# First attention layer of a small language model: four turns of a loop over pairs of batches become one straight program of two offset streams

## The chip, the cores and the metric

The kernel runs on one core of a Trainium2 chip. The time is device time in microseconds (us) of one execution. A core has five engines that work side by side, each through its own instructions in a fixed order: TensorE (PE in the profile, its weight loads PEld), VectorE (DVE), ScalarE (ACT), GpSimd (POOL) and SyncE (SP), which here only starts DMA transfers. They wait for each other by semaphores: an instruction that waits holds up everything behind it on its engine.

## The reference, cut to what matters

Eight batches of 512 tokens with 256 features pass an embedding, two layers (each an attention and a second block) and come out as rows. Only the attention of the first layer is touched. For each batch it computes:

```python
w = _layernorm(h)                                     # 512 x 256, 16 heads of 16
local = _sliding_window_attention(w)                  # 7 windows of 128 tokens, stride 64; softmax(w w^T / 4) w
glob  = _compressed_global_attention(w, gm, conv_w, conv_b)   # 64 keys by a convolution of stride 4, 64 learned ones
bc    = _information_broadcast(w)                     # roll-and-add, as products with a circulant matrix
gate  = sigmoid(concat(local, glob) @ mix_w + mix_b)
mixed = gate * local + (1 - gate) * glob + bc
h     = h + mixed @ out_w + out_b
x1    = _layernorm(h)                                 # for the next block, which also needs
s     = x1 @ routing_tokens                           # the scores of a router
```

## The kernel before, in words

`layer0_attention` (from L164) first loads tables and weights. Then the loop `with nc.Fori(0, B // STREAMS) as pair` makes four turns. In each turn two batches are worked on by two streams, 0 and 1, that have tiles and semaphores of their own (`H[k]`, `PSA[k]`, `sig[k]`; a tile's name ends in `_0` or `_1`). Every engine has a generator `program(k)` that yields a stage number before each piece of work, and `side_by_side` issues the pieces of both streams by stage number. Both streams have the same numbers, so each piece of stream 0 is followed by the same piece of stream 1. After each turn a barrier of all engines, a clearing of all semaphores and the jump back follow; the next two batches are loaded only then.

The pieces of one batch, in the names that the prediction uses:

- preparation: the load of `h` (L311), layer norm with `Sqrt` on ACT (L511), transposes and a convolution for the compressed keys (L589, L597), the circulant products (L608, two halves of eight), the keys split into three bf16 parts (L525 on ACT, L378 to L380 on DVE), then for eight half tiles the transposes (L638, L647), their copies (L521 on ACT, L385 on DVE) and the products whose maximum bounds the softmax (L628, reduced on DVE at L404)
- the negatives of the maxima (L429 to L433 on DVE, turned at L657 on PE and copied at L539 on ACT)
- units: 7 windows and 4 global tiles, each in two half steps, so 22 half steps: scores on PE (L675, or L677 and L678), `Exp` on ACT (L545), values on PE (L700); after every second one the outputs are copied (L440), turned (L713) and scaled (L447 to L453) on DVE
- gates: four tiles, each with transposes (L734), the gate product (L743), `Sigmoid` on ACT (L560), mixing on DVE (L479 to L481), a transpose (L756), the output product (L765) and the sum into `h` (L486, L487)
- tail: layer norm with `Sqrt` (L570), transposes and copies (L773, L574), the router's product (L778, L501), and the stores of `h`, `x1` and `s` (L325, L328, L331), for all of which SP waits at the end

The scores of a half step overwrite `psA`, which the exponential of the half step before reads, so within one stream scores and exponentials alternate. A function on ACT that lies in another table than the one before has a table load (`ACT_TABLE_LOAD`) ahead of it; copies need none.

Of the kernel before, what the change touches and what calls it, by code (L numbers as in the profile page):

```python
# [17 lines left out]
BF16 = mybir.dt.bfloat16  # L18
# [4 lines left out]
P = 128  # L23
# [139 lines left out]

def layer0_attention(nc, d):  # L164
# [9 lines left out]
    with Scope(nc) as s:  # L174
# [69 lines left out]

        class Signals:
# [12 lines left out]
        sig = [Signals(k) for k in range(STREAMS)]  # L258

# [34 lines left out]
        units = [("window", w) for w in range(NWIN)] + [("global", j) for j in range(NT)]  # L294
        NH2 = 2 * len(units)
# [6 lines left out]
        SCORE = GATES + 4 * NT + 2  # L302

        with nc.Fori(0, B // STREAMS) as pair:
            with nc.Block() as block:
                @block.sync
                def _(sp):
                    def program(k):
                        w, b = sig[k], pair * STREAMS + k
                        yield 0  # L310
                        sp.dma_start(H[k][:, :, :], rows(d["h0"], b)).then_inc(w.h_in, 16)  # L311
                        yield CONV

                        sp.wait_ge(w.xn_ready, NT)
                        xp, xs = XP[k], XS[k]
                        sp.dma_start(xs[0:64, :, :], xp[64:128, 0:NT - 1].rearrange("p t h s -> p t (h s)")).then_inc(w.xs_in, 16)
                        sp.dma_start(xs[64:128, :, :], xp[0:64, 1:NT].rearrange("p t h s -> p t (h s)")).then_inc(w.xs_in, 16)
                        yield UNIT + 2 * NWIN

                        sp.wait_ge(w.lo_ready, NWIN // 2)  # L320
                        sp.dma_start(LS[k][64:128, 0:NT - 1, :], LO[k][0:64, :, :]).then_inc(w.ls_in, 16)
                        sp.dma_start(LS[k][0:64, 1:NT, :], LO[k][64:128, :, :]).then_inc(w.ls_in, 16)
                        yield SCORE
                        sp.wait_ge(w.h_ready, NT)
                        sp.dma_start(rows(d["h1"], b), H[k][:, :, :]).then_inc(w.h_out, 16)  # L325
                        yield SCORE + 1
                        sp.wait_ge(w.x1_ready, NT)
                        sp.dma_start(rows(d["x1"], b), LE[k][:, :, :]).then_inc(w.h_out, 16)  # L328
                        yield SCORE + 3
                        sp.wait_ge(w.sc_ready, 1)  # L330
                        sp.dma_start(d["s"][bass.ds(b, 1)].rearrange("a r t -> (a r) t"), SC[k]).then_inc(w.h_out, 16)  # L331
                        sp.wait_ge(w.h_out, 48)
                    side_by_side(program)

                @block.gpsimd
                def _(pool):
                    def program(k):
                        w, sb = sig[k], SB[k]
                        for j in range(NT):

                            yield TURN + 2 * j - 0.5
                            x = XP[k][:, j, :, 0:HD]
                            pool.wait_ge(w.xn_ready, NT)
                            if j:
                                pool.wait_ge(w.tb_psum, 2 * j)
                            nc.gpsimd.tensor_copy(sb[:, :, 0:4:3, :], x[:, :, None, :].to_broadcast([P, NH, 2, HD]))
                            nc.gpsimd.tensor_copy(sb[:, :, 5, :], x).then_inc(w.sb_hi, 1)
                    side_by_side(program)

                @block.vector  # L350
                def _(dve):
                    def program(k):
                        w = sig[k]
                        h, st, mv, sd, rstd, xp, gp, mx, rec = H[k], ST[k], MV[k], SD[k], RSTD[k], XP[k], GP[k], MX[k], REC[k]
                        le, lo, ls, gl, bc, z, gate, m = LE[k], LO[k], LS[k], GL[k], BC[k], Z[k], GATE[k], MIXED[k]
                        psA, psO, psX = PSA[k], PSO[k], PSX[k]
                        order = Chain(dve, w.dve_order)
                        yield 0

                        dve.wait_ge(w.h_in, 16)  # L360
                        norm_stats(dve, order, h, st, mv, w.mv_ready, NT)
                        yield 0.5
                        dve.wait_ge(w.sd_ready, 1)
                        order.step(nc.vector.reciprocal(rstd[:, :], sd[:, :]))
                        dve.wait_ge(w.mv_ready, 1)
                        for j in range(NT):
                            nc.vector.tensor_scalar(xp[:, j, :, 0:HD], h[:, j, :].rearrange("p (h d) -> p h d", d=HD),
                                                    mv[:, j, 0:1], rstd[:, j:j + 1], ALU.subtract, ALU.mult)\
                                .then_inc(w.xn_ready, 1)
# [18 lines left out]
                        def split_tokens(j):  # L388
# [3 lines left out]
                            if j:  # L392
                                dve.wait_ge(w.tb_psum, 2 * j)
# [2319 lines left out]
```

## Time and profile before

| | us |
|---|---|
| median of 3 runs | 4293.93 (4291.65 to 4299.22) |
| the profiled execution | 4300.37 |
| its span | 4298.5 |
| the four turns of the loop | 883.17 |

Over the whole span PE is busy 81%, DVE 41%, ACT 39% and POOL 8%; the mean granted TensorE clock is 0.911 of full speed (2.4 GHz). The loop is a fifth of the span. Rows of the timeline give start, duration, engine, line, operation and tiles; a row with x4 stands for four such instructions that follow each other closely. In brackets stands the idle time of the engine ahead of it and what ended it.

### The profile page before, as it was taken

The numbers are of one execution on the slowest core, as the hardware profiler recorded it, in microseconds if no ns is written. First come the engines' busy times: TensorE is split into PE (matmuls) and PEld (weight loads), VectorE is DVE, ScalarE is ACT, GpSimd is POOL, SyncE is SP. The second block draws the span as 40 slices with busy tenths as digits, with TensorE's granted clock in tenths as the row PEclk, the third lists the DMA queues.
The fourth block names the chain that finished last, engine by engine and source line by source line (L and its number), as shares of the span: only waits on it lengthen the run. The fifth ranks groups of instructions, "written<-read, shape, count | busy, mean of one in ns | idle before, by whom it ended". The sixth has DMA issues, their size and how long they took to land. (4 is left out here: it accounts for less than half of the span.)

```text
span 4298.5 us, 61812 instructions
## 1 busy us (share of the span) xinstructions
PE 3487.2 (81%) x23398; PEld 2321.1 (54%) x23398; DVE 1749.3 (41%) x4965; ACT 1670.4 (39%) x3923; POOL 357.6 (8%) x368
## 2 busy tenths in 40 slices
PE   2878787878999999979999999968888783498990
PEld 2656565655666666655655555535444451265660
DVE  2646464645666667724444444433122221000002
ACT  0525253535666665534554444432322221121220
POOL 3000000002111111100000000000000003200005
PEclk9888888888999999989999999989999896698995
DMA  6010101012112112130000000010000002222116
GB/s 214 9 39 9 39 9 39 2 56 68 49 50 50 49 50 50 46 111 15 13 23 24 24 25 24 19 56 13 17 20 10 30 10 66 67 81 81 40 50 166
DMA packets 159482, 194.80 MB, mean 45 GB/s; under 512 B 28073, under 2 KB 131532, under 8 KB 158064
## 3 DMA queue, kind: packets, MB, share of 16 engines
q1 hardware_dynamic: 151536, 176.31, 13.5%
q0 software_dynamic: 7680, 14.75, 1.3%
q8 instruction: 191, 3.13, 0.3%
q14 instruction: 75, 0.61, 0.1%
HBM read 98.16 MB, written 59.02 MB: 37 GB/s over the span
## 5 line engine op out<-in xcount | busy, mean ns | idle before, releaser
L1237 ACT ACTIVATE E<-sm,nm 128x256 f32<-128x256 f32 (+1 forms) x512 | 240.2, 472 | 279.6 <-DVE nm L1175 274.0
L2558 DVE TENSOR_TENSOR eo<-psO,b 128x256 f32<-128x256 f32 x64 | 27.2, 424 | 564.3 <-PE psO L2528 564.3
L1322 PE MATMUL psR<-zT,wqk 128*128 128x512 f32 x512 | 250.3, 613 | 0.1
L2517 PE MATMUL psA<-xT,w 128*128 128x512 f32 x512 | 228.1, 604 | 1.3 <-ACT xT L2539 1.3
L2528 PE MATMUL psO<-w,hT 128*128 128x256 f32 x1024 | 225.3, 381 | 1.6 <-ACT hT L2547 1.6
L2547 ACT ACTIVATE hT<-psA,b 128x512 f32<-128x512 f32 x128 | 88.0, 687 | 334.0 <-PE psA L2517 334.0
L545 ACT ACTIVATE E<-psA 128x1024 f32<-128x1024 f32 x176 | 179.7, 1023 | 91.6 <-PE psA L678 53.0
L2437 POOL DMA_INDIRECT disp_dram<-hx,put x64 | 62.9, 982 | 1810.9 <-DVE put L2415 1791.7
L2528 PEld LDWEIGHTS psO<-w,hT 128*128 128x128 f32 x1024 | 193.2, 190 | 30.8 <-ACT hT L2547 3.2
L1531 PE MATMUL psR<-uT,wkv 128*128 128x384 f32 x512 | 195.0, 505 | 0.8 <-ACT wkv L1691 0.8
L1175 DVE CUSTOM_DVE_ANT_0 sm<-psS,mask 128x256 f32<-128x256 f32 (+1 forms) x512 | 169.5, 387 | 44.7 <-PE psS L1339 27.4
L1537 PE MATMUL psR<-wkv,uT 128*128 128x512 f32 x384 | 184.0, 603 | 0.0
L1891 PE MATMUL psS<-kT,qT 64*64 64x129 f32 (+2 forms) x1536 | 117.9, 409 | 66.4 <-issue 52.3
L1355 PE MATMUL psO<-eT,v 128*64 128x128 f32 x1792 | 129.5, 284 | 46.7 <-ACT eT L1254 46.4
L2517 PEld LDWEIGHTS psA<-xT,w 128*128 128x128 f32 x512 | 99.2, 194 | 121.1 <-issue 118.2
L1858 ACT ACTIVATE E<-psS,nm 128x129 f32<-128x129 f32 (+1 forms) x256 | 104.3, 420 | 137.6 <-DVE nm L1803 137.6
L1339 PE MATMUL psS<-qk 64*128 64x256 f32 (+1 forms) x1024 | 133.8, 381 | 21.2 <-DMA qk<-rot 18.8
L1355 PEld LDWEIGHTS psO<-eT,v 128*64 128x64 f32 x1792 | 99.5, 139 | 85.1 <-issue 80.8
L1186 DVE TENSOR_TENSOR E<-E,rr 128x1024 f32<-128x1024 f32 (+1 forms) x128 | 139.7, 1091 | 4.4
L1122 POOL TENSOR_TENSOR rot<-prod 128x512 f32<-128x512 f32 x64 | 81.5, 1274 | 681.7 <-DVEq L1152 681.7
L1254 ACT COPY eT<-psT 128x512 f32<-128x512 f32 (+1 forms) x256 | 123.0, 532 | 31.7 <-PE psT L1369 26.1
L1339 PEld LDWEIGHTS psS<-qk 64*128 64x128 f32 x1024 | 84.4, 190 | 93.5 <-issue 59.1
(359 smaller groups left out, 7153.4 us busy)
## 6 DMA issues: line engine op xcount, KB each, us to landing
qk<-rot SPq DMA_DIRECT2D x512, 64.0 KB, 2.0
w<-ew_dram SPq DMA_DIRECT2D x16, 1024.0 KB, 9.4
h<-h_dram SPq DMA_DIRECT2D x24, 512.0 KB, 5.3
disp_dram<-blank SPq DMA_DIRECT2D x4, 2048.0 KB, 15.3
x<-x_dram SPq DMA_DIRECT2D x16, 512.0 KB, 4.3
xd<-disp_dram SPq DMA_DIRECT2D x8, 1024.0 KB, 5.5
eo_dram<-eo SPq DMA_DIRECT2D x8, 1024.0 KB, 6.7
h_dram<-h_emb SPq DMA_DIRECT2D x8, 512.0 KB, 5.7
```

Of the source, the lines that this page charges most:

```text
L545: nc.scalar.activation(EX[k][:, i % 2, :], psA[:, :, :].rearrange("p q n -> p (q n)"), ACT.Exp, scale=HD ** -0.5).then_inc(w.exp_done, 1)
L1175: last = nc.vector.tensor_tensor_reduce(sm[:, k, q, 2 * P - w:], psS[:, q % 2, c0 + 2 * P - w:c0 + 2 * P], mask[:, 2 * P - w:], 1.0, -NEG, ...
L1186: nc.vector.tensor_tensor(e, e, rr[:, k, :, None].to_broadcast([P, 4, w]), ALU.mult).then_inc(en_ready, 1)
L1237: last = nc.scalar.activation(E[:, k, q, 2 * P - w:], sm[:, k, q, 2 * P - w:], ACT.Exp, bias=nm[:, k, q:q + 1], scale=-1.0, accum_out=rs[: ...
L1254: nc.scalar.copy(eT[:, i % 2, 2 * half:2 * half + 2, a:, :], psT[:, half, :].rearrange("p (h c q) -> p h c q", h=2, q=P)[:, :, a:, :]).the ...
L1322: last = nc.tensor.matmul(ps, w, zT[:, b % 2, c, :], start=(c == 0), stop=(c == 1))
L1339: last = nc.tensor.matmul(psS[:, q % 2, c0:c0 + w], qk[r, u % 2, 0, q // 2, P * n:P * n + P], qk[r, u % 2, 1, q // 2, k0:k0 + w], start=Tr ...
L1355: last = nc.tensor.matmul(psO[r:r + FD, P * half:P * half + P], v[:, u % 2, n - 1 + c, FD * q:FD * q + FD], eT[:, i % 2, q, c, :], start=( ...
L1531: last = nc.tensor.matmul(ps[:, 0:CTX], wkv[:, g, c, P * hp:P * hp + P], uT[:, c, :], start=(c == 0), stop=(c == 1))
L1537: last = nc.tensor.matmul(ps, uT[:, c, P * t:P * t + P], wkv[:, g, c, INNER + 512 * n:INNER + 512 * n + 512], start=(c == 0), stop=(c == 1))
L2517: last = nc.tensor.matmul(psA[:, n % 4, :], w1[:, k % 2, c, P * n:P * n + P], xT[:, i % 2, c, :], start=(c == 0), stop=(c == 1))
L2528: last = nc.tensor.matmul(psO[:, q % 2, 0:C], hT[:, i % 2, n, P * t:P * t + P], w2[:, k % 2, n, :], start=(n == 0), stop=(n == HC - 1))
```

## The change

The loop is gone. Each engine has a generator `batch(k, turn)`, stream k runs its four batches in a row, and `merge_streams` issues the pieces of both streams by a planned time. `when` turns a stage number into that time by a table, in which a batch takes 180 and stream 1 stands 90 behind stream 0. Semaphores are no longer cleared between batches; each wait adds what the batches before have counted (`Past`). Before the load of a stream's next batch SP waits for the three stores of its last one. There is no barrier between batches. The work of a batch is the same, and the rest of the kernel is unchanged.

```diff
+def merge_streams(batch, when):
+    def stream(k):
+        for i in range(B // STREAMS):
+            for stage in batch(k, i):
+                yield when(k, i, stage)
+    running = {k: stream(k) for k in range(STREAMS)}
+    due = {k: (next(running[k]), k) for k in running}
+    while due:
+        k = min(due, key=due.get)
...
+        PERIOD = 180
+        TIMES = ((0, 0), (SHIFT, 80), (GATES, 135), (SCORE + 4, PERIOD))
+        def when(k, i, stage):
+            for (s0, t0), (s1, t1) in zip(TIMES, TIMES[1:]):
+                if stage <= s1:
+                    return PERIOD * i + PERIOD / 2 * k + t0 + (t1 - t0) * (stage - s0) / (s1 - s0)
-        with nc.Fori(0, B // STREAMS) as pair:
-            with nc.Block() as block:
-                    def program(k):
-                        w, b = sig[k], pair * STREAMS + k
-                        yield 0
-                        sp.dma_start(H[k][:, :, :], rows(d["h0"], b)).then_inc(w.h_in, 16)
+        with nc.Block() as block:
+                def batch(k, turn):
+                    w, past, b = sig[k], Past(turn), turn * STREAMS + k
+                    yield 0
+                    if turn:
+                        sp.wait_ge(w.h_out, past.h_out)
+                    sp.dma_start(H[k][:, :, :], rows(d["h0"], b)).then_inc(w.h_in, 16)
...
-                        act.wait_ge(w.mv_ready, 1)
+                    act.wait_ge(w.mv_ready, past.mv_ready + 1)
...
-                    side_by_side(program)
-            s.clear([x for w in sig for x in w.all])
+                merge_streams(batch, when)
```

In these listings a name in brackets is the semaphore that the instruction waits for; its last digit is the stream. First ScalarE, from the last piece of the gates to the end of a turn, before:

```order
L560 ACTIVATE E_1<-E_1 128x256 [waits mixed_ready_1_1,z_ready_1_1]
L567 COPY E_0<-psX_0 128x256 [waits y_psum_1_0,mixT_psum_1_0]
L567 COPY E_1<-psX_1 128x256 [waits y_psum_1_1,mixT_psum_1_1]
L570 ACT_TABLE_LOAD
L570 ACTIVATE sd_0<-mv_0,eps 128x4 [waits mv_ready_1_0]
L570 ACTIVATE sd_1<-mv_1,eps 128x4 [waits mv_ready_1_1]
L574 COPY xT_0<-psX_0 128x512 [waits x1t_psum_1_0]
L574 COPY xT_1<-psX_1 128x512 [waits x1t_psum_1_1]
```

Now ScalarE at the place where stream 1 ends its first batch and stream 0 begins the units of its second:

```order
L617 COPY E_1<-psX_1 128x256 [waits y_psum_1_1,mixT_psum_1_1]
L589 COPY ngT<-psX_0 128x512 [waits ng_psum_1_0]
L620 ACT_TABLE_LOAD
L620 ACTIVATE sd_1<-mv_1,eps 128x4 [waits mv_ready_1_1]
L595 ACT_TABLE_LOAD
L595 ACTIVATE E_0<-psA_0 128x1024 [waits s_done_1_0] x2
L624 COPY xT_1<-psX_1 128x512 [waits x1t_psum_1_1] x2
L595 ACTIVATE E_0<-psA_0 128x1024 [waits pv_done_1_0,s_done_1_0] x2
L561 ACT_TABLE_LOAD
L561 ACTIVATE sd_1<-mv_1,eps 128x4 [waits mv_ready_1_1]
L595 ACT_TABLE_LOAD [waits pv_done_1_0]
L595 ACTIVATE E_0<-psA_0 128x1024 [waits s_done_1_0]
```

The square roots of stream 1 (`sd_1`, L620 for the tail, L561 for its next batch) stand among the exponentials of stream 0 (L595), each with a table load ahead and one behind. In the stage there are 39 table loads now; the loop had 4 in each of its four turns.

Then VectorE at the end of a turn, before:

```order
L497 TENSOR_SCALAR le<-h1t,mv_1,rstd_1 128x256 [waits mv_ready_1_1,dve_order_1_1]
L497 TENSOR_SCALAR le<-h1t,mv_1,rstd_1 128x256 x3
L501 COPY E_0<-psO_0 4x512 [waits sc_psum_1_0]
L501 COPY E_1<-psO_1 4x512 [waits sc_psum_1_1]
L305 UNCONDITIONAL_BRANCH
L304 REGISTER_ALU [waits barrier_Pool_Activation_PE_DVE_SP_release]
```

And VectorE now, where stream 0 ends its first batch and stream 1 is in its first units (`sa` is the copy of the unit's outputs, L490; `rec_1` its scaling):

```order
L490 COPY sa<-psO_1 128x512 [waits pv_done_1_1]
L551 COPY E_0<-psO_0 4x512 [waits sc_psum_1_0]
L497 RECIPROCAL rec_1<-psX_1 128x16 [waits ov_turned_1_1]
L499 TENSOR_SCALAR rec_1<-rec_1,wgt 128x16 [waits dve_order_1_1]
L503 TENSOR_TENSOR le<-psX_1,rec_1 128x256 [waits dve_order_1_1]
L854 BN_STATS st_0<-h1t 128x6 [waits h_in_1_0]
L854 BN_STATS st_0<-h1t 128x6 x3
L857 BN_AGGR mv_0<-st_0 128x2 [waits dve_order_1_0]
L857 BN_AGGR mv_0<-st_0 128x2 x3
L490 COPY sa<-psO_1 128x512 [waits ov_turned_1_1,pv_done_1_1]
L414 RECIPROCAL rstd_0<-sd_0 128x4 [waits sd_ready_1_0]
```

The statistics of stream 0's next batch (L854), which wait for its load, stand between the first and the second unit of stream 1.

## Rows read from the trace of the kernel before

**Rows 1.** The page's first line.

```profile
span 4298.5 us, 61812 instructions
```

**Rows 2.** Stretches by turn: length, busy time of each engine, granted clock, DMA share, GB/s.

```profile
292.27:513.81 221.54, 170.77 (x1968) 137.47 (x1968) 121.24 (x286) 94.54 (x117) 8.72 (x16) 0.85 0.08 23
...
sum 883.17, PE 681.10 PEld 548.72 DVE 484.70 ACT 379.44 POOL 34.69; mean PE 170.28 PEld 137.18 DVE 121.17 ACT 94.86 POOL 8.67
```

**Rows 3.** The second turn by part, same columns.

```profile
292.27:302.23 9.96, 0.00 (x1) 0.00 (x1) 5.07 (x22) 1.73 (x4) 0.00 (x0) 0.50 0.37 111
302.23:333.00 30.77, 26.32 (x137) 21.76 (x138) 9.15 (x21) 8.71 (x11) 1.99 (x4) 0.89 0.11 28
333.00:378.50 45.50, 31.40 (x393) 28.40 (x394) 41.77 (x79) 20.80 (x23) 6.74 (x12) 0.80 0.00 1
378.50:451.50 73.00, 71.09 (x1276) 56.41 (x1274) 35.02 (x81) 46.79 (x46) 0.00 (x0) 0.95 0.05 13
451.50:496.60 45.10, 34.61 (x144) 27.43 (x142) 22.43 (x58) 13.15 (x26) 0.00 (x0) 0.85 0.00 1
496.60:513.81 17.21, 7.36 (x24) 3.46 (x24) 7.79 (x29) 3.36 (x7) 0.00 (x0) 0.76 0.36 122
```

**Rows 4.** Timeline between two turns.

```profile
286.76 2.02 SPq L331 DMA_DIRECT2D s_dram<-E  x2
...
291.50 1.28 ACT L511 ACT_TABLE_LOAD   x1 [6.87 <-PEq L78]
292.27 1.67 SPq L311 DMA_DIRECT2D h1t<-h_dram  x2
296.41 1.41 DVE L805 BATCH_NORM_STATS2 st<-h1t 128x6 f32<-128x256 f32 x4 [8.10 <-DMA h1t<-h_dram]
```

**Rows 5.** Timeline of VectorE in the tail of the second turn.

```profile
496.68 1.40 DVE L805 BATCH_NORM_STATS2 st<-h1t 128x6 f32<-128x256 f32 x4
...
507.80 0.68 DVE L501 COPY E<-psO 4x512 f32<-4x512 f32 x1 [4.62 <-PE psO L778]
```

**Rows 6.** Timeline of TensorE in the units.

```profile
388.02 0.62 PE L675 MATMUL psA<-bT,aT 96*128 96x128 bf16 x8
388.57 0.64 PE L700 MATMUL psO<-E,xs 128*32 128x128 f32 x16
389.14 0.66 PE L713 MATMUL psX<-ident,sa 128*128 128x128 f32 x4
389.64 0.61 PE L675 MATMUL psA<-bT,aT 96*128 96x128 bf16 x8
```

**Rows 7.** Timeline of ScalarE in the units, and at the global ones.

```profile
379.29 1.28 ACT L545 ACT_TABLE_LOAD   x1
380.59 1.94 ACT L545 ACTIVATE E<-psA 128x1024 f32<-128x1024 f32 x2
...
390.29 1.02 ACT L545 ACTIVATE E<-psA 128x1024 f32<-128x1024 f32 x1 [0.58 <-PE psA L675]
...
425.07 1.02 ACT L545 ACTIVATE E<-psA 128x1024 f32<-128x1024 f32 x1 [1.07 <-PE psA L678]
427.16 1.02 ACT L545 ACTIVATE E<-psA 128x1024 f32<-128x1024 f32 x1 [1.07 <-PE psA L678]
```

**Rows 8.** Timelines of TensorE, ScalarE and VectorE in the preparation.

```profile
305.16 8.24 PE L597 MATMUL psA<-convw,xT 128*64 128x256 f32 x32
313.33 7.17 PE L608 MATMUL psO<-xp,circ 128*128 128x256 f32 x32
310.43 0.85 ACT L525 CAST sa<-gp 128x768 bf16<-128x768 f32 x1 [4.58 <-DVE gp L373]
331.54 0.43 DVE L378 TENSOR_TENSOR r<-xp,sa 128x256 f32<-128x256 f32 x1 [2.45 <-ACT sa L533]
...
333.14 0.42 DVE L378 TENSOR_TENSOR r<-xp,sa 128x256 f32<-128x256 f32 x1
343.43 2.35 DVE L404 TENSOR_REDUCE mx<-psA 128x8 f32<-128x1024 f32 x2
345.70 1.27 DVE L385 COPY bT<-psO 96x1024 bf16<-96x1024 bf16 x2
```

**Rows 9.** Timelines of TensorE and VectorE in the gates.

```profile
452.62 3.72 PE L743 MATMUL psA<-mixw,E 128*128 128x256 f32 x16
460.16 5.31 PE L743 MATMUL psA<-mixw,E 128*128 128x256 f32 x16
465.30 1.89 PE L765 MATMUL psA<-outw,E 128*128 128x256 f32 x8
```

More of the change, by code:

```diff
@@ L161, in _ @@
                 sp.wait_ge(blanked, 64)
+def merge_streams(batch, when):
[7 more added lines that the diff above has]
+        k = min(due, key=due.get)
+        try:
+            due[k] = (next(running[k]), k)
+        except StopIteration:
+            del due[k]
 def layer0_attention(nc, d):
@@ L243, in layer0_attention @@
                  "y_psum", "h_ready", "x1_ready", "x1t_psum", "x1t_ready", "sc_psum", "sc_ready", "dve_order")
+        units = [("window", w) for w in range(NWIN)] + [("global", j) for j in range(NT)]
+        NH2 = 2 * len(units)
         class Signals:
@@ L258, in layer0_attention, with __init__ @@
         sig = [Signals(k) for k in range(STREAMS)]
+        class Past:
+            def __init__(self, n):
+                (self.h_in, self.h_out, self.sd_ready, self.mv_ready, self.xn_ready, self.xs_in, self.xc_ready, self.ct_psum,
+                 self.ct_ready, self.conv_done, self.gt_ready, self.sb_hi, self.hi_ready, self.sa_ready, self.sb_ready,
+                 self.ta_psum, self.ta_ready, self.tb_psum, self.tb_ready, self.ga_hi, self.ga_ready, self.s1_done,
+                 self.s1_used, self.neg_ready, self.ng_psum, self.ng_ready, self.bc_done, self.bc_used, self.s_done,
+                 self.exp_done, self.pv_done, self.ov_ready, self.ov_turned, self.o_used, self.lo_ready, self.ls_in, self.local_ready,
+                 self.cat_psum, self.cat_ready, self.z_psum, self.z_ready, self.gate_ready, self.mixed_ready,
+                 self.mixT_psum, self.mixT_ready, self.y_psum, self.h_ready, self.x1_ready, self.x1t_psum,
+                 self.x1t_ready, self.sc_psum, self.sc_ready) = [n * x for x in (
+                     16, 48, 2, 2, NT, 32, 1, 1,
+                     1, 1, 1, NT, NT, NT, NT,
+                     2 * NT + 2, 2 * NT + 2, 2 * NT, 2 * NT, 1, 1, 2 * NT,
+                     2 * NT, 1, 1, 1, 2, 2, NH2,
+                     NH2, NH2, len(units), len(units), len(units), NWIN // 2, 32, 1,
+                     NT, NT, NT, NT, NT, NT,
+                     NT, NT, NT, NT, NT, 2,
+                     2, 1, 1)]
         with nc.Block() as block:
@@ L292, in _ @@
                 nc.vector.tensor_copy(sel[:, :, :], EX[0][:, :, :].rearrange("p a (h k) -> p (a h) k", k=P))
-        units = [("window", w) for w in range(NWIN)] + [("global", j) for j in range(NT)]
-        NH2 = 2 * len(units)
         CONV, GTURN, TURN = 1, 4, 7
```

869 lines of the change are left out of this document (435 added, 434 removed).

## The prediction

> **What bounds the kernel now.** I read the page first: a span of 4298.5 us [rows 1], of which the four turns of the loop are 883.17 us [rows 2]. Nothing else moves, so only these count. A turn takes 221.5 us for two batches, 110.4 us a batch on the mean of four, with PE busy 171 us and DVE 121 us of it [rows 2]: no engine is full over the turn. Then I cut the turn into parts [rows 3]. The load and layer norm (10 us) and the tail (17 us) leave PE almost idle; in the transposes and maxima DVE is busy 41.8 of 45.5 us; in the units PE is busy 71 of 73 us at clock 0.95; the gates are a chain among three engines with PE busy 34.6 of 45.1 us. Parts with different bounds are what an offset can lay over each other. How much that brings depends on the order in which the pieces stand, because each engine goes through them in order, so I followed the new order once through a half period, with durations of the rows. H is the length of a half period: from the point where one stream has mixed its last gate tile to the same point of the other stream. One batch is finished in each H.
>
> **The floor.** PE's work of one batch at full clock: convolution 3.5 us (16 of the 32 rows of two batches, at the 0.22 us that the circulant's rows of the same shape take, 7.17 / 32, [rows 8]), circulant 7.2 us (2 halves of 7.17/2), units 34 us (half of the 73 us less its slow start and end), gates 13 us (four times 3.72/2 + 1.89/2 + some 0.6 us of transposes, [rows 9]), transposes and maxima 11 us, small pieces 3 us: 72 us. So H is at least 72 us, and what follows is waiting.
>
> **H, part by part**, with 0 at the last mixing of stream A, when stream B has its last maximum left:
>
> a. The change-over, until B's fifth exponential: 23.5 us. A's chain: the maximum and the negatives of B stand ahead on DVE (2.4 us), then A's last sum (to 3.3), its statistics (1.8 us with their second step, to 5.1), the root (to 5.5), the scaling (1.4 us, to 7.1), two rounds of transposes and copies that stand behind B's first scores and exponentials (to 11.4), the router's product (to 12.7) and its copy (0.7 us, to 13.5). The same chain in the loop, for two streams, ran from 496.68 to 508.5 [rows 5], 11.8 us; here it takes 10.2 from 3.3. Then the store of `s`: in the loop 4.7 us lie between the issue of the first of two such stores and the release of the barrier [rows 4], of which I take 2.3 us for one transfer. Only then does the load of A's next batch start, at 15.9, and it takes 4.14 us (292.27 to 296.41, [rows 4]), so to 20.0; statistics and root to 22.2; a table load of 1.30 us (379.29 to 380.59, [rows 7]) to 23.5. B's fifth exponential stands behind that root on ACT, and its second outputs behind those statistics on DVE, as the listings show. B alone would be there by 14.8 us. So 8.7 us of every half period are an open wait for a store and a load. In the loop the same store and load were also in the open, once for two batches.
>
> b. B's half steps 5 to 14, beside the preparation of A: 30.7 us. A half step takes PE 0.55 + 0.57 + half of 0.50 us = 1.37 us [rows 6] and its chain 1.61 us (scores to exponential 0.65, from 389.64 to 390.29; exponential to scores 0.96; [rows 6, 7]). PE's work here is 10 x 1.37 + 0.5 + 3.5 + 7.2 + 0.5 = 25.4 us. To this come 2 us since PE starts slow after an idle stretch (in [rows 3] the part with the load ran at granted clock 0.50, that is at 1.2 GHz, and convolutions right after it took 8.24 us where 32 equal products took 7.17 later, [rows 8]) and 3.3 us since the cast of the keys (0.85 us, [rows 8]) stands behind six exponentials on ACT, and DVE waits for it with the split, and PE's second circulant half for DVE.
>
> c. B's eight global half steps: 18.5 us. Their pitch is 2.09 us (425.07 to 427.16, [rows 7]), 16.8 us in all, and the first split of A's tokens costs 1.7 us.
>
> d. B's gates beside the rest of A's transposes and maxima: 37.1 us. To the first mixing 12.2 us, then rounds of 10.1, 9.0 and 5.8 us. DVE has in a round of two half tiles a split of 1.6 us (331.54 to 333.14), two maxima of 1.14 and two copies of 0.6 us [rows 8], 5.1 us, and 2.9 us of gate work; PE a gate product of 1.75 and an output product of 0.87 us at full clock (half of 3.72 and of 1.89, [rows 9]). In the loop the two gate chains took 45.1 us for two batches and the transposes and maxima 45.5 us [rows 3], so 45.3 us for one batch of both: here 8 us are gained.
>
> Sum: 23.5 + 30.7 + 18.5 + 37.1 = 109.8 us. PE was taken at full clock in d; in the loop the gates ran at 0.85 and the maxima at 0.80 [rows 3], and a gate product at low clock takes 5.31 us where it takes 3.72 [rows 9]. Granted clocks of 0.80 to 0.85 mean that 30 to 40% of that time was at the low level, which on 15 us of PE on the chain would be some 3 to 5 us; since PE has more to do beside it now, I add only 1.2 us: H = 111 us. At these sizes a half period is no shorter than a batch in the loop (110.4 us): the barrier (about 4 us a turn) and 8 us of d are gained, and the open wait, once a turn, is now once a batch, and blocks both streams.
>
> **The ends.** Before the first half period stream 0 prepares alone: 10 us for the load and norm, 17 us for convolution and circulant, 24 us for the maxima, 52 us with the rest. The first half period has no tail ahead: H - 9.8. Six full ones follow. In the last, stream 1 is alone: 7 us to its first exponential, 44 us of units, 29 of gates, 15 of tail, 95 us. With 3 us to the next part: 52 + (H - 9.8) + 6 H + 95 + 3 = 140 + 7 H. For H = 111 this is 917 us, 34 us more than 883.2. The break-even is H = 106.1. The profiled execution took 4300.37 us, so it would be 4334; it lies 6.4 us above the median of 4293.93, so I predict 4328 us.
>
> **Table loads.** There are 39 where there were 16. In a half period two lie on the chain of exponentials (one behind each root, 2.6 us, in the sum); the others run while ACT waits. The load at 379.29 is followed by an exponential after 1.30 us [rows 7]. The Trainium skill, "ScalarE: Activation LUTs", section "Rules for kernel authors", says to do all of one table set before switching, which speaks against this order. Its section "What ACT_TABLE_LOAD costs" adds a drain of 1.38 us to each switch; this trace has none there. By the page two such loads a half period would cost another 2 x 1.38 x 7 = 19 us, 4347 us (an estimate from that page).
>
> **Costs I can't read.** Straight code instead of a loop: at nothing, as PE was busy without a gap of fetching in the units [rows 3]; up to 1 us a batch if not. The store of `s`: 1.5 to 4.7 us [rows 4], a width of 22 us in the total. PE's clock in d, where some 15 us of PE lie on the chain: at full clock H is 109.8; slow for half of them 117.3, or 961 us; slow for all of them 125, or 1015 us.
>
> **Rivals.**
> 1. Faster: the change-over doesn't block. The place is B's second to fifth half step. If A's tail runs ahead of B's first exponentials, or B has less left before its units and comes to them later, the store and load lie beside B's work, and up to 8.7 us of each H go: H = 102.3, 140 + 716 = 856 us, 27 less than before, 4267 us. It decides from 4.9 us of the 8.7 on. For it: B's gate products and maxima can be late by themselves, and then the wait is paid once. Against it: both streams hang on the same orders, so what is late before the change-over moves A's tail too. With better overlap in d as well (DVE's 8 us a round, 32 + 1 us instead of 37.1) H = 98 and 4237 us.
> 2. Clearly slower: the streams wait for each other more than I followed, or PE stays at low clock for most of d. H = 117: 959 us, +76, 4370 us. For it: [rows 3] shows 0.80 and 0.85 in just these parts. Against it: PE has more work beside them now.
> 3. No change: H between 105 and 107.5, within 0.2% (8.6 us, about what a measurement of this kernel tells from none).
> 4. The offset isn't kept, and the streams drift into step: then H = 110.4 - 4/2 us without barriers, 140 + 7 x 108.4 = 899 us, 4310 us. Against it: the orders are fixed.
>
> **Chances.** My forecast with H of 108 to 114: 0.40. Rival 1: 0.31. Rival 2: 0.16. Rival 3: 0.10. Rival 4: 0.03. So faster 0.31, same 0.10, slower 0.59. The range goes from 4262 (H = 101.6) to 4375 us (H = 117.7); the forecast's own range is 4307 to 4349.
>
> **What would show it.** In the timeline of the changed kernel, ACT idle 6 to 9 us before the root of the next batch among the exponentials, released by DVE, and DVE idle until the load lands; a distance of about 111 us between loads of `h`; in b a wait of DVE on the cast; in d rounds of 10 us. I am wrong if loads of `h` stand less than 106 us apart, or if the exponentials run through the change-over without a gap.

## The result and the profile after

The changed kernel takes 4374.95 us (median of four runs, 4374.12 to 4375.74) where the kernel before takes 4294.77: a ratio of 1.0184, 95% interval 1.0168 to 1.0200. Forecast were 4328 us, so the sign was right and the size (34 us against 80) was not. The time lies at the very end of the stated range (4375), and only by luck: in the stage that was changed the loss was 98 us, more than the range had room for (H up to 117.7), and a part of the kernel that nobody touched gave some of it back. Of the four executions of `a_off20_early` below one ran at a granted clock of 0.64 and took 5564.5 us; its numbers are those of the other three.

The page of the changed kernel, answering to [rows 1]:

```profile
span 4373.9 us, 61672 instructions
...
q8 instruction: 140, 2.29, 0.2%
```

The span grew by 75.4 us. The changed stage, from its first load of `h` to the first load of the next stage, went from 883.2 to 981.2 us: 98.0 more. The rest of the kernel, in which nothing was changed, became 22.6 us *shorter*. Both numbers need explaining, and each hides a part of the other in the time of the kernel. (The profiled execution of the kernel before took 4300.37 us, 5.6 above its median, so a few of the 22.6 us can be chance.)

SyncE's timeline of the changed kernel, in extract, gives the half periods (start, duration, queue, line, transfer):

```profile
252.84 0.40 SPq L359 DMA_DIRECT2D h1t<-h_dram  x1
...
494.22 0.38 SPq L359 DMA_DIRECT2D h1t<-h_dram  x1
613.72 0.37 SPq L359 DMA_DIRECT2D h1t<-h_dram  x1
...
852.54 0.38 SPq L359 DMA_DIRECT2D h1t<-h_dram  x1
1051.84 0.40 SPq L1109 DMA_DIRECT2D x<-x_dram  x1
```

From 252.84, the first load that has to wait, to 852.54 there are five half periods: H = 119.9 us on the mean, where 111 was forecast and a batch took 110.4 before [rows 2].

The half period from 474.5 us (stream 0 mixes its last gate tile) to 594.0 (stream 1 does), cut as the prediction cut it into change-over, units, global units and gates; columns as in [rows 2]:

```profile
474.50:501.60 27.10, 14.27 (x130) 8.46 (x130) 11.99 (x39) 11.95 (x14) 0.00 (x0) 0.75 0.17 59
501.60:532.80 31.20, 27.52 (x296) 21.60 (x296) 8.88 (x23) 12.03 (x14) 0.96 (x2) 0.89 0.06 15
532.80:551.70 18.90, 17.93 (x314) 14.47 (x312) 9.71 (x22) 11.62 (x14) 1.55 (x2) 1.00 0.09 23
551.70:594.00 42.30, 29.70 (x247) 25.00 (x246) 29.88 (x61) 15.07 (x23) 2.59 (x4) 0.84 0.00 1
```

Against the forecast 23.5, 30.7, 18.5 and 37.1 us, two parts fit to half a microsecond and two are too long: the change-over by 3.6 and the gates by 5.2 us. They are the parts with the lowest granted clock. From last mixing to last mixing there are six half periods, and this is a middling one: the six take 117.7 to 121.0 us, of which the change-over 26.2 to 28.1, the units with the global ones 50.1 to 51.7 (50.1 in this one, 49.2 forecast) and the gates 38.5 to 42.8. Cut finer, the same view shows where TensorE's clock was at its low level (0.50 is 1.2 GHz throughout, 1.00 is 2.4 GHz throughout); the last four rows are the gates, from sigmoid to sigmoid and to the last mixing:

```profile
481.20:488.00 6.80, 4.97 (x42) 3.73 (x42) 0.30 (x1) 3.21 (x4) 0.00 (x0) 0.50 0.22 77
488.00:494.20 6.20, 6.20 (x57) 2.80 (x56) 1.76 (x4) 2.59 (x3) 0.00 (x0) 0.72 0.00 1
...
551.70:564.30 12.60, 9.00 (x77) 7.28 (x77) 7.67 (x16) 4.53 (x7) 0.00 (x0) 0.73 0.00 1
564.30:574.20 9.90, 7.25 (x78) 6.19 (x75) 7.33 (x15) 3.92 (x6) 1.97 (x3) 1.00 0.01 2
574.20:584.40 10.20, 7.30 (x38) 6.24 (x38) 6.78 (x17) 3.92 (x6) 0.62 (x2) 0.67 0.00 0
584.40:594.00 9.60, 6.14 (x60) 5.29 (x58) 8.10 (x17) 2.70 (x5) 0.00 (x0) 1.00 0.00 0
```

What that does to single operations stands in TensorE's timeline: the transposes of the tail, the router's product (L828), and the gate product (L793) of tiles 0, 1 and 2:

```profile
486.12 1.09 PE L823 MATMUL psX<-ident,le 128*128 128x128 f32 x4 [0.77 <-ACT xT L624]
...
488.85 3.18 PE L828 MATMUL psO<-xT,rt 128*4 128x512 f32 x4
...
560.56 3.24 PE L793 MATMUL psA<-mixw,E 128*128 128x256 f32 x8
...
569.37 1.95 PE L793 MATMUL psA<-mixw,E 128*128 128x256 f32 x8
...
580.37 3.55 PE L793 MATMUL psA<-mixw,E 128*128 128x256 f32 x8
```

The router's product takes 3.18 us where 1.3 were in the sum. The same gate product takes 3.24, 1.95 and 3.55 us in tiles that stand at 0.73, 1.00 and 0.67.

VectorE's timeline has the wait for the next batch's load, and the last step of mixing of the four gate tiles (L531):

```profile
498.15 1.41 DVE L854 BATCH_NORM_STATS2 st<-h1t 128x6 f32<-128x256 f32 x4 [3.39 <-DMA h1t<-h_dram]
...
566.03 0.50 DVE L531 TENSOR_TENSOR E<-E,bc 128x256 f32<-128x256 f32 x1
...
576.30 0.42 DVE L531 TENSOR_TENSOR E<-E,bc 128x256 f32<-128x256 f32 x1
...
587.73 0.43 DVE L531 TENSOR_TENSOR E<-E,bc 128x256 f32<-128x256 f32 x1
...
593.56 0.43 DVE L531 TENSOR_TENSOR E<-E,bc 128x256 f32<-128x256 f32 x1
```

From 551.7 the mixings end after 14.8, then 10.2, 11.4 and 5.8 us more; forecast were 12.2, 10.1, 9.0 and 5.8. The gates' miss is therefore 2.6 us in tile 0 and 2.4 us in tile 2, and nothing in tiles 1 and 3: it lies in the two tiles where the clock was low.

The next half period of the same trace shows how much of that is the clock. In it the gate products of tiles 0 and 2 both run at full clock (the row with 699.70 is that of tile 2, and 696.09:705.88 is its round):

```profile
673.20:711.72 38.52, 25.66 (x248) 21.83 (x246) 29.87 (x61) 15.10 (x23) 2.59 (x4) 0.96 0.00 1
...
696.09:705.88 9.79, 7.80 (x66) 6.92 (x66) 7.86 (x18) 3.36 (x6) 0.00 (x0) 0.83 0.00 0
```

```profile
699.70 1.95 PE L793 MATMUL psA<-mixw,E 128*128 128x256 f32 x8
```

Its gates take 38.5 us, with mixings after 12.7, 10.2, 9.8 and 5.8. So of the 5.2 us that the gates took too long, 3.8 are the clock, 2.1 in tile 0 and 1.6 in tile 2; the other 1.4 us stay at full clock and are a sum that was too small, 0.8 of it in tile 2.

ScalarE's timeline shows the change-over and the exponentials behind it:

```profile
479.89 1.28 ACT L595 ACT_TABLE_LOAD   x1
481.19 1.02 ACT L595 ACTIVATE E<-psA 128x1024 f32<-128x1024 f32 x1
...
500.00 0.30 ACT L561 ACTIVATE sd<-mv,eps 128x4 f32<-128x4 f32 x1 [5.07 <-DVE mv L857]
...
518.24 1.02 ACT L595 ACTIVATE E<-psA 128x1024 f32<-128x1024 f32 x1 [4.35 <-PE psA L725]
522.91 1.03 ACT L595 ACTIVATE E<-psA 128x1024 f32<-128x1024 f32 x1 [3.65 <-PE psA L725]
...
531.79 1.03 ACT L595 ACTIVATE E<-psA 128x1024 f32<-128x1024 f32 x1 [6.12 <-PE psA L725]
```

The root of the next batch waits 5.07 us for VectorE, which waits for the load: that is the forecast open wait. The three waits of part b are the convolution and the two circulant halves standing ahead of scores on TensorE. An exponential follows its table load after 1.30 us, as in [rows 7].

### The profile page after: what moved, and what is told of

It reads as the page before. It is cut to its first block and busy times, and to the rows that moved or that the text cites. A ratio compares the mean times of both kernels' runs of the same rounds, so it can differ in the third digit from the quotient of the medians.

```text
span 4373.9 us, 61672 instructions
## 1 busy us (share of the span) xinstructions
PE 3531.0 (81%) x23398; PEld 2333.9 (53%) x23398; DVE 1750.4 (40%) x4965; ACT 1697.0 (39%) x3946; POOL 364.0 (8%) x368
## 5 line engine op out<-in xcount | busy, mean ns | idle before, releaser
L595 ACT ACTIVATE E<-psA 128x1024 f32<-128x1024 f32 x176 | 180.3, 1024 | 230.5 <-PE psA L725 169.8
L2566 PEld LDWEIGHTS psA<-xT,w 128*128 128x128 f32 x512 | 98.6, 193 | 119.9 <-issue 117.0
L725 PE MATMUL psA<-bT,aT 96*128 96x128 bf16 x896 | 84.8, 250 | 92.3 <-ACT E L595 91.8
L1404 PEld LDWEIGHTS psO<-eT,v 128*64 128x64 f32 x1792 | 99.5, 139 | 86.2 <-issue 80.4
```

The costliest lines, as they stand in the source:

```text
L595: nc.scalar.activation(EX[k][:, i % 2, :], psA[:, :, :].rearrange("p q n -> p (q n)"), ACT.Exp, scale=HD ** -0.5).then_inc(w.exp_done, 1)
L1404: last = nc.tensor.matmul(psO[r:r + FD, P * half:P * half + P], v[:, u % 2, n - 1 + c, FD * q:FD * q + FD], eT[:, i % 2, q, c, :], start=( ...
L2566: last = nc.tensor.matmul(psA[:, n % 4, :], w1[:, k % 2, c, P * n:P * n + P], xT[:, i % 2, c, :], start=(c == 0), stop=(c == 1))
```

## The experiments

**Is it the straight code or the offset?** `a_step` keeps the straight code and takes the offset away.

```diff
-                    return PERIOD * i + PERIOD / 2 * k + t0 + (t1 - t0) * (stage - s0) / (s1 - s0)
+                    return 180 * i + 0 * k + t0 + (t1 - t0) * (stage - s0) / (s1 - s0)
```

> Straight code as in the changed kernel, but both streams at the same planned time (offset 0), so the order inside a batch is that of the loop. It separates taking the loop away from offsetting the streams. Theory (the offset costs, by an open wait for store and load once a batch and by TensorE at low clock): the stage falls from 981 us to some 865 us (the loop's 883 less about 4 us of barrier in each of four turns), the whole to about 4255 us. Rival (the straight code itself costs): it stays within 20 us of 4375 us.

Measured: 4267.86 us, ratio 0.9936 (0.9919 to 0.9952). The stage takes 870.1 us, 5 more than expected (the whole is 13 above), with turns of 216.2, 215.6, 218.5 and 219.7. The second turn, columns as in [rows 2]:

```profile
288.23:503.82 215.59, 168.57 (x1968) 136.17 (x1968) 121.06 (x286) 93.69 (x115) 8.54 (x16) 0.87 0.08 24
```

Straight code without barriers is 13.1 us better in the stage, and another 22 us better elsewhere (span 4263.7 us). Some 5 of the 13 can be chance or the place of the code: in `b_pad100` and `b_pad100r` below, whose stage is that of the kernel before, the four turns take 878.8 and 878.1 us and not 883.2. The offset of half a period costs 981.2 - 870.1 = 111 us by itself: the whole loss is the offset's, and the gain of the straight code hides a part of it. A batch takes 108.8 us in step (870.1 / 8) and 119.9 here; eight times the 11.1 us between them are 89, and the other 22 are the two ends where one stream is alone.

**The clock in the change-over.** `a_fill` repeats the scores of half steps 0 and 4 (same operands, same result), so that TensorE multiplies where it waited.

```diff
-                        for c in range(8):
+                        for c in [c for _ in range({0: 6, 4: 12}.get(i, 1)) for c in range(8)]:
```

> The changed kernel, in which TensorE repeats the score products of half step 0 six times and those of half step 4 twelve times, into the same tile with the same result, at the two places where it would otherwise idle while ScalarE waits. Theory (10 of the 120 us of a half period are products at low clock, some of them since TensorE idles in the change-over): the granted clock after both places is full, 3 to 6 us a half period go, 20 to 40 us in all, 4335 to 4355 us. Rival (the clock is no cause, the order of waits is): 4375 us or, by the added work, up to 4395 us.

Measured: 4357.29 us, 2 above the expected range, ratio 1.0136 (1.0119 to 1.0152), H = 115.3. In the half period that answers to the one above, the change-over went from 27.1 to 24.5 us and its clock from 0.75 to 0.93, not to full, although TensorE has more to do; the router's product took 2.08 us:

```profile
468.50:493.00 24.50, 19.01 (x258) 14.69 (x258) 11.90 (x39) 11.93 (x14) 0.00 (x0) 0.93 0.20 66
```

```profile
481.50 2.08 PE L828 MATMUL psO<-xT,rt 128*4 128x512 f32 x4
```

Added work made the kernel faster by 17.7 us. Nothing was taken away and every engine keeps its order, so what the repeats bring must come by way of the clock, 4.6 us in each half period. On the mean of the six, 3.0 of them lie in the change-over and 1.8 in the units right behind it; the gates did not change (41.5 and 41.6 us).

**The open wait.** `a_early` starts the next load behind the stores of `h` and `x1`, without waiting for the router's product and the store of `s`.

```diff
-                    if turn:
-                        sp.wait_ge(w.h_out, past.h_out)
-                    sp.dma_start(H[k][:, :, :], rows(d["h0"], b)).then_inc(w.h_in, 16)
+                    if not turn:
+                        sp.dma_start(H[k][:, :, :], rows(d["h0"], b)).then_inc(w.h_in, 16)
...
+                    sp.wait_ge(h_free[k], 16 * (turn + 1))
+                    if turn + 1 < B // STREAMS:
+                        sp.dma_start(H[k][:, :, :], rows(d["h0"], b + STREAMS)).then_inc(w.h_in, 16)
```

> The changed kernel, but the next batch's load waits only for the store of h (a semaphore of its own) and is issued right behind the store of x1; the first scaled output and the second exponential of the next batch wait for the other stores. Theory (the store of s and the load lie open in every half period): the idle of ScalarE ahead of the next batch's root falls from 5 us to about 0, the change-over from 27 to about 20 us, 6 to 7 us a half period, 45 us in all: 4330 us. Rival (the change-over waits for something else, so that the load lands early without use): within 10 us of 4375 us.

Measured: 4356.8 us where 4330 was expected, ratio 1.014 (1.0123 to 1.0157), H = 116.4. ScalarE's wait ahead of the root, and the change-over:

```profile
490.78 0.30 ACT L566 ACTIVATE sd<-mv,eps 128x4 f32<-128x4 f32 x1 [1.58 <-DVE mv L864]
```

```profile
468.84:492.39 23.55, 14.23 (x130) 8.47 (x130) 11.87 (x39) 11.96 (x15) 0.00 (x0) 0.78 0.22 68
```

The wait fell from 5.07 to 1.58 us and the change-over by 3.5: half of what I expected. The prediction priced the wait at 8.7 us, since stream B alone would be at its fifth exponential after 14.8 us. It is not: with the load out of the way it comes there after 23.5 us, because B's own scores and outputs stand in line with A's tail on TensorE and VectorE, at a clock of 0.78.

**Another plan, and a smaller offset.** `a_gap24` plans 204 where 180 stood and 102 for the offset; `a_off45` keeps 180 and an offset of 45.

```diff
-                    return PERIOD * i + PERIOD / 2 * k + t0 + (t1 - t0) * (stage - s0) / (s1 - s0)
+                    return 204 * i + 102 * k + t0 + (t1 - t0) * (stage - s0) / (s1 - s0)
```

> The changed kernel with a planned period of 204 instead of 180, the parts of a batch keeping their lengths: in the order the tail of a stream stands ahead of the other's first exponential, and the next batch's statistics stand behind ten exponentials instead of four. Theory (what is late is set by where these two pieces stand in the order): the open wait of 5 us goes, but the preparation moves on into the gates and lengthens them; a half period of 112 to 118 us, 4320 to 4360 us. Rival (the place in the order is of no weight): 4375 us within 10.

> The changed kernel with stream 1 planned 45 instead of 90 behind stream 0, a quarter of a period. Theory (each stream's waits hold up the other wherever the two orders cross, and the ends grow with the offset): between the two in step (4268 us) and the half period (4375 us), 4290 to 4350 us, the distance of two loads of one stream 215 to 235 us. Rival (only the half period is bad, since there the tail meets the first exponentials): at or under 4268 us.

Measured: `a_gap24` 4360.69 us, ratio 1.0155 (1.0138 to 1.0172), 0.7 us outside what was expected, and H = 117.2, inside. Its theory held only by half: the idle time ahead of the root did fall, to 0.73 us, but the gates became shorter (34.0 to 35.8 us) and not longer; the change-over took 28 to 31 us instead, with ScalarE idle 6.01 us ahead of the copy of the negatives. `a_off45` 4328.21 us, ratio 1.0067 (1.005 to 1.0083): 232.5 us for two batches, that is 116.3 a batch. With an offset of 0 it is 108.8, with 90 it is 119.9: over these three the loss is not a property of one order, it grows with the offset.

**The clock in the gates.** Three kernels: `a_fill2` is `a_fill` with the transposes ahead of the gate products of tiles 1 to 3 made five times over, `a_early_fill` is `a_early` and `a_fill` together, `a_early_fill3` repeats in it the products of the limit in half tiles 0 and 4, the latter between the mixing of tile 1 and the gate product of tile 2.

```diff
-                        for c in range(4):
+                        for c in [c for _ in range(5 if j else 1) for c in range(4)]:
```

> As the kernel that repeats the score products of half steps 0 and 4 (4357 us, half periods of 115.3 us), and TensorE also repeats the four transposes of the gates' tiles 1 to 3 five times each, into the same tile with the same result, right ahead of its waits for the mixing. Theory (in the gates 42.3 us go where 37.1 were worked out, since TensorE runs at low clock in two of four rounds, granted 0.73 and 0.67): with TensorE busy there the clock stays full, the gates take 38 to 39 us, a half period 112 us, 4330 to 4340 us. Rival (the gates are long through the order of waits, at any clock): the clock rises but the half period stays at 115 us or grows by the added products, 4357 to 4370 us.

> The changed kernel with both the early load and the repeated score products of half steps 0 and 4. Alone they took the half period from 119.9 to 116.4 and to 115.3 us. Theory (two separate shares of the half period, and a stage of 140 us plus seven half periods): half period 111.5 to 113 us, stage 923 to 931 us, 4318 to 4326 us, still slower than the kernel before, since the two ends where one stream is alone stay. Rival (both take the same idle away): half period 115 us, 4345 us or more.

```diff
-                        for n in range(8):
+                        for n in [n for _ in range({0: 6, 4: 5}.get(i, 1)) for n in range(8)]:
```

> The kernel of a_early_fill, with the products of the limit (L678) of half tiles 0 and 4 repeated 6 and 5 times over, same operands and same result, so that PE multiplies where it waits for VectorE's split ahead of the gate products. Theory that the gates' excess over 37.1 us is the lower granted clock, and that the clock falls because PE stands still there: the third stretch of the gates goes from 0.66 to near 1.0, the half period from 112.7 to 109.5 to 111.5 us, 4322 to 4332 us. Rival that the clock of the gates isn't what their length hangs on, or that more products there don't raise it: the third stretch stays at 0.66 or the half period stays at 112 to 114 us, 4335 to 4342 us.

`a_fill2` took 4361.15 us, ratio 1.0155 (1.0138 to 1.0172), H = 118.1. Tiles 0 and 2 stayed slow (0.75 and 0.83; the gate products still took 3.32 and 3.55 us there), and the repeats cost time: the clock did not rise, which neither side had expected.

`a_early_fill` took 4337.87 us, ratio 1.0093 (1.0076 to 1.011), H = 112.7. Here tile 0 happens to be at full clock and tile 2 is not, so one trace holds both. Gate products of tiles 0 and 2, and the mixings of tiles 0, 1 and 2:

```profile
542.70 1.99 PE L800 MATMUL psA<-mixw,E 128*128 128x256 f32 x8 [0.23 <-ACT E L609]
...
561.25 3.50 PE L800 MATMUL psA<-mixw,E 128*128 128x256 f32 x8
```

```profile
546.92 0.50 DVE L536 TENSOR_TENSOR E<-E,bc 128x256 f32<-128x256 f32 x1
...
557.19 0.42 DVE L536 TENSOR_TENSOR E<-E,bc 128x256 f32<-128x256 f32 x1
...
568.57 0.43 DVE L536 TENSOR_TENSOR E<-E,bc 128x256 f32<-128x256 f32 x1
```

Counted from the end of the last global exponential (534.75) tile 0 is mixed after 12.7 us, where it took 14.8 in the changed kernel: 2.1 us for the clock of one tile, and close to the forecast 12.2. Tile 2, still slow, needs 11.4 us as it did there. All six half periods of this kernel are alike in both. H was within the 111.5 to 113 us that I expected; the whole was not (4338 where 4318 to 4326 were expected), since the ends of the stage did not shrink with H.

`a_early_fill3` took 4388.78 us, ratio 1.0213 (1.0196 to 1.023), outside of what either side expected. In tile 2:

```profile
561.00:571.00 10.00, 9.36 (x74) 8.90 (x75) 5.33 (x12) 2.44 (x4) 0.00 (x0) 0.66 0.01 2
```

```profile
568.09 2.01 PE L800 MATMUL psA<-mixw,E 128*128 128x256 f32 x8
```

```profile
566.63 1.23 DVE L457 TENSOR_REDUCE mx<-psA 128x8 f32<-128x1024 f32 x1 [2.86 <-PE psA L685]
```

The gate product is fast now (2.01 us for 3.50), yet the stretch is still at 0.66: the clock was low during the repeats ahead of it, which take 4.47 us, and VectorE waits 2.86 us for them. Tile 2 takes 12.8 us here. That is the longest tile 2 of the six half periods; in the other five it takes 11.3 us, no less than the 11.4 with the slow gate product, and there tile 0 or tile 1 has a slow one instead. H is 114.0. So products in this place only spend the low stretch on themselves, or move it. They do not test whether the clock falls because TensorE stood still, for the longest wait of tile 2 lies ahead of them and stayed. In the changed kernel it is this one:

```profile
576.78 0.69 PE L806 MATMUL psX<-ident,E 128*128 128x128 f32 x2 [2.81 <-DVE E L531]
```

In `a_early_fill3` it is 2.81 us as well; in `a_fill2` it fell to 1.07, with another of 1.75 behind it, and tile 2 was slow all the same. But the fast tile 2 of the changed kernel (699.70) has the same 2.81 us ahead of it. What starts the low stretch in the gates I can't say. The longer half periods make the stage 3 us longer than in `a_early_fill`; another 47 us are in the next experiment.

**Why the rest of the kernel changed.** The stage at 1922 to 2868 us before holds a loop of seven turns, untouched by the change. A turn before, after, and in two kernels made for the question: `b_pad100` and `b_pad400` are the kernel *before* with 100 and 400 small idle products on TensorE in the embedding, whose code stands ahead of everything. (`b_pad100r` is the first of them again, timed in three rounds. The 400 also take time themselves, as the first layer's stage starts 123 us later.)

```diff
+            @block.tensor
+            def _(pe):
+                pe.wait_ge(cleared, 1)
+                for _ in range(100):
+                    nc.tensor.matmul(idle[:, :], blank[:, 0:P], blank[:, 0:32], start=True, stop=True)
```

> The kernel before, with 100 small matmuls more on TensorE in the embedding, where TensorE is idle until 71 us, into a tile that nothing reads. They only move the code of TensorE that follows. It is about the 22 us that all straight variants gain behind the first attention, nearly all in seven turns of a later loop, 3.5 us each (119.9 against 116.4 us). Theory (the place of that loop in TensorE's code decides how its code is loaded again): the turn of the later loop may change to another of few values, at 116 to 120 us, and the number of instruction transfers in it with it. Rival (it is that an earlier loop is gone): 119.9 us a turn and 9 instruction transfers, as before.

> The same with 400 such matmuls, four times the shift of code. Theory (place of the code): at this shift or at that of 100 the later loop's turn differs from 119.9 us. Rival (the earlier loop): 119.9 us a turn with both.

> The kernel before with 100 small matmuls more in the embedding, once more, timed in rounds. One execution gave 4277 us, with turns of the later loop of 116.2 instead of 119.7 us. Theory (the place of the code is what the straight variants gain behind the first attention): 4272 to 4282 us, faster than before by 0.3 to 0.5%. Rival (chance of one execution): 4294 us.

One turn of that loop in the kernel before: its window, TensorE's wait at the head of the turn (total, times, longest), and the instruction queue in one turn (packets, MB, share of the DMA engines):

```profile
2158.31:2278.19 119.88, 110.47 (x803) 68.32 (x803) 54.55 (x159) 55.51 (x164) 0.00 (x0) 0.96 0.07 22
```

```profile
PE psS L1891 <- issue: 8.9, 1, 8.9
```

```profile
q8 instruction: 9, 0.15, 0.5%
```

The same in the changed kernel, where a turn has no row for that queue:

```profile
2253.56:2369.91 116.35, 110.56 (x804) 68.39 (x804) 54.55 (x159) 55.57 (x164) 0.00 (x0) 0.97 0.07 21
```

```profile
PE psS L1940 <- PEq L78: 5.2, 1, 5.2
```

And with 400 idle products, with nine packets a turn again:

```profile
2278.49:2402.62 124.13, 112.18 (x803) 69.30 (x803) 54.55 (x159) 55.51 (x164) 0.00 (x0) 0.94 0.07 22
```

```profile
PE psS L1898 <- issue: 8.4, 1, 8.4
PE psR L1531 <- issue: 2.9, 1, 2.9
```

With 100 idle products the turns are 115.0 to 116.6 us, without a packet from the second on, and the kernel is *faster*: 4276.08 us, ratio 0.9946 (0.993 to 0.9963; a single execution before took 4277.27). With 400 five of the seven are 124.1 to 125.6 us, and the kernel takes 4443.51 us in its one execution. `a_early_fill3` has this third kind of turn too, 123.7 us on the mean of the last six where `a_early_fill` has 116.2, which makes its 47 us. The work of a turn is the same in all of these (803 or 804 products). What differs is where the loop's code lies behind the code ahead of it; the first loop stands in both padded kernels, so its absence is not the cause.

**A version that beats both.** The same early load, with an offset of 0 and of 20:

```diff
-                    return PERIOD * i + PERIOD / 2 * k + t0 + (t1 - t0) * (stage - s0) / (s1 - s0)
+                    return 180 * i + 20 * k + t0 + (t1 - t0) * (stage - s0) / (s1 - s0)
```

> Straight code with both streams at the same planned time (the one at 4268 us), and the early load of the next batches behind the stores of h and x1. Theory (store of s and load lie open once a turn also here): three turns of some 217 us lose 5 to 8 us each, 15 to 24 us: 4244 to 4253 us. Rival (the streams in step hide the load behind each other): 4262 to 4272 us as without it.

> Straight code with the early load and stream 1 planned 20 behind stream 0. In step the early load gave 4249 us. Theory (an offset buys nothing here, its end costs what it is long): turns of a stream of 207 to 215 us as in step, and about 20 us of end, 4255 to 4285 us. Rival (a small offset lays VectorE's maxima of one stream beside TensorE's units of the other): turns under 203 us, 4225 to 4245 us.

`a_step_early` took 4249.39 us, ratio 0.9901 (0.9884 to 0.9917), as expected, with turns of 211.6 us and a stage of 853.3. `a_off20_early` took 4241.32 us, ratio 0.9865 (0.9845 to 0.9884), with turns of 208.3: the time is that of the rival, the turns are those of the theory:

```profile
268.30:476.70 208.40, 169.89 (x1971) 133.68 (x1969) 122.23 (x287) 102.59 (x123) 8.42 (x16) 0.90 0.08 24
```

Against the loop (221.5 us and 0.85, [rows 2]) this is 13 us less a turn, with the same work on TensorE. The stage takes 850.4 us, 33 less than the loop and 3 less than without an offset, so most of it is the early load (17 us from `a_step` to `a_step_early`) and the straight code. What else the kernel gained, some 24 us of its span, lies outside the stage; `b_pad100`, with the loop in place, gets most of that too.

## Why the prediction was wrong

Point by point, by its own steps.

- *The mechanism.* Right in kind: the offset brings no overlap that pays for a change-over once a batch, as against once for two. `a_step` isolates it, 111 us for the offset alone. Of the 11.1 us a batch between the two orders `a_early` and `a_fill` take away 3.5 and 4.6, and both together 7.2; what the other 3.9 are is not shown. The table loads cost what the sum had (1.30 us to the exponential, no drain), so the estimate by the page "ScalarE: Activation LUTs" of the Trainium skill was rightly left aside.
- *The ends.* Right for the changed kernel: 140 + 7 H with the measured 119.9 is 979 us, against 981.2. Not as a rule for others: for `a_early_fill` it gives 929 us and measured are 945.3. Its six half periods between last mixings are 7.1 us shorter each, but the stretch ahead of them grew from 163.2 to 166.2 us and the one behind them from 99.5 to 103.0, as the repeats cost there and buy nothing.
- *Parts b and c.* Right in the half period shown, 31.2 and 18.9 us for 30.7 and 18.5, and 2.0 us short together on the mean of the six; in the next one b runs at 0.85 and not 0.89 and takes 1.6 us longer. The cast behind the exponentials, and the scores behind convolution and circulant, are in the trace.
- *The step that failed: the clock.* The prediction said that low clock "would be some 3 to 5 us" on the gates, and then "I add only 1.2 us", because TensorE has more to do there. The gates measured 5.2 us over the sum, 2.6 in tile 0 and 2.4 in tile 2, the tiles at low clock; the half period with both gate products at full clock gives 3.8 of it back, and `a_early_fill` the same 2.1 in tile 0. The other 1.4 us are a sum too small at any clock. More work on TensorE did not keep the clock up: part d ran at 0.84, as the gates (0.85) and the maxima (0.80) of the loop did in [rows 3].
- *The same step, in part a.* There I took no clock at all, though [rows 3] has the parts with the load and the tail at 0.50 and 0.76. The chain to the store of `s` was forecast at 13.5 us and took 18.3: 1.9 of it on the router's product, the rest on transposes and products that take 1.1 us where they take 0.65. The store took 1.5 us and not 2.4, which gives 0.9 back. `a_fill` shows the cause: more work, higher clock, 3.0 us less in the change-over and 1.8 behind it. Together: 8.8 us of misses in a and d and 0.9 in b and c, less the 1.2 us that I had added for the clock, are the 8.5 us between 111 and the 119.5 of this half period.
- *The size of the open wait.* Named rightly (ScalarE idle 5.07 us before the root, where 6 to 9 were to be seen), priced wrongly: 8.7 us in the text, 3.5 by `a_early`. This did not touch the sum, but it did touch the rivals. Rival 1 would have gained 3.5 us of each H and not 8.7; from 111 us that leads to 107.5, which is no longer faster than before, so 0.31 was too much for it.
- *The rest of the kernel at nothing.* Wrong by 22.6 us, and in the direction that helps the forecast, by luck. Of it 20.0 us are the later loop (946.4 to 926.4 us). So the stage alone was missed by 64 us (98 for 34), the kernel by only 46 (80 for 34).
- *The rivals.* Rival 2, low clock in the gates with H = 117 and 4370 us, is nearest to what came, with a chance of 0.16. That its 4370 us are so close is the same luck: its stage was 76 us longer, and measured are 98. Its "for it" was the right row; its "against it", more work beside the gates, is answered by the clock of 0.84.

What stays open: why the clock falls in tiles 0 and 2 of the gates. `a_fill2` and `a_early_fill3` put products in two places of the gates, and neither raised it over the whole. In the change-over the low clock comes after TensorE stood idle for 4.43 us; in the gates a fast and a slow tile 2 have the same wait ahead of them.

## What to carry to other kernels

Before laying two streams out of phase, count what each batch then does alone: here a change-over of 26 to 28 us at three quarters of the clock, once a batch and in front of both streams, outweighed every overlap, and an early load with a small offset (20 of 180) or none was the best. Where the trace before shows a low granted clock in a part, put the price of it into the sum at what the rows say, and don't reason it away by the work that will stand beside it. Read all half periods of a trace and not one alone: here one of six had both gate products at full clock where the others had a slow one, and that is the comparison that one would otherwise have to build. And compare the untouched stages first: a change of code length moved an unrelated loop by 3%, enough to turn the sign of a small result.

## What the runs showed of the hardware

A loop's time hangs on where its code lies. In the three kinds of turn of the same loop (116.3, 119.9 and 124.1 us) TensorE waits at the head 5.2, 8.9 and 8.4 us, the third with a second stall of 2.9 us inside (3.5 in the next turn) and 1.6 us more of products; the 3.5 us between the first two kinds are this stall alone (3.7 us by the waits). The nine packets of the slower kinds are 0.15 MB, some 16 KB each. That this queue brings TensorE's code shows in `a_fill`, whose page has 2048 instructions and 8 packets more than that of the changed kernel, 256 instructions a packet:

```profile
q8 instruction: 148, 2.42, 0.2%
```

The Trainium skill, "Runtime: NRT & Kernel Launch", section "Instruction fetch mechanics", says that TensorE's instruction memory is refilled in blocks of 16 KiB and that a taken branch to code outside of what is held has to wait for a fetch; the size of the packets agrees, and the wait at the head of the turn is 3.7 us longer where they come. By its 64 bytes an instruction the 803 products with their 803 weight loads are some 103 KB of the 128 KiB that it gives TensorE (an estimate from that page). That this nearly full memory is why a shift decides between none and nine fetched blocks is my reading; the runs show that a shift does it (`b_pad100`, `b_pad400`), not by which boundary, nor why the nine packets hold more (some 147 KB) than the turn's products and weight loads.

The second surprise is that repeated products in a wait can pay: `a_fill` adds 128 products to each batch and is 0.4% faster than the kernel without them: at the higher clock the products behind them take less, the router's for one 2.08 us instead of 3.18. In the gates the same trick cost time.
